# Unread matrix products on zeros in the head of a six-block attention kernel

**Profile.** How to read it: one execution, slowest core, us unless ns; L and a number is a source line. 1 busy time by engine, 2 the same in 40 slices (tenths; PEclk the granted TensorE clock), 3 DMA queues, 4 the chain that set the end, 5 groups by cost and what they waited for, 6 DMA issues and landing times.

```text
span 1187.8 us, 20011 instructions
## 1 busy us (share of the span) xinstructions
PE 1122.9 (95%) x7168; PEld 578.0 (49%) x7168; DVE 839.2 (71%) x1818; ACT 785.1 (66%) x1778; POOL 105.2 (9%) x171
## 2 busy tenths in 40 slices
PE   4799999999998999999999999989999999999897
PEld 1334443445454354554544564435455556555454
DVE  4888989856754487666576877766757767887763
ACT  3177777687665676677577757775766786676661
POOL 6110111112121010000000000000000000000000
PEclk9999999899989999999999999999999999999999
DMA  3312231303310000000000000000000000000000
GB/s 100 97 47 47 67 73 43 86 17 88 80 35 3 1 2 1 1 1 1 1 2 1 1 1 1 1 1 9 2 1 1 1 1 1 1 1 2 1 9 18
DMA packets 17481, 25.10 MB, mean 21 GB/s; under 512 B 5352, under 2 KB 9448, under 8 KB 17000
## 3 DMA queue, kind: packets, MB, share of 16 engines
q1 hardware_dynamic: 15912, 22.00, 7.2%
q0 software_dynamic: 1472, 1.82, 0.5%
HBM read 7.72 MB, written 1.05 MB: 7 GB/s over the span
## 4 chain that ended last, share of the span: by engine, by line
PE 83%; DVE 7%; ACT 6%; issue 2%; POOL 1%; DMA 1%; SPq 0%; ACTq 0%; DVEq 0%; POOLq 0%
PE ps_a L1012 14%; PE ps_o L1056 10%; PE ps_g L791 9%; PE ps_o L988 8%; PE ps_b L1026 6%; PE ps_a L967 4%; PE ps_o L1060 4%; PE ps_b L944 4%; PE ps_g L801 3%; PE ps_g L824 3%; PE ps_g L901 3%; PE ps_b L1035 2%; PE ps_g L923 2%; PE ps_a L944 2%; DVE neg L1417 2%
## 5 line engine op out<-in xcount | busy, mean ns | idle before, releaser
L1428 DVE TENSOR_REDUCE neg_max<-ps_a 128x2 f32<-128x1024 f32 (+1 forms) x192 | 207.2, 1079 | 103.5 <-PE ps_a L1012 103.3
L1132 ACT ACTIVATE p_t<-ps_a 128x512 f32<-128x512 f32 (+1 forms) x384 | 207.8, 593 | 95.4 <-PE ps_a L967 93.0
L1177 ACT ACTIVATE p_t<-ps_b 128x512 f32<-128x512 f32 x320 | 177.8, 602 | 84.3 <-PE ps_b L1026 39.1
L1012 PE MATMUL ps_a<-k,q 64*128 64x512 f32 (+1 forms) x1024 | 196.6, 480 | 2.4 <-ACT p L1156 2.4
L1156 ACT ACTIVATE p<-ps_a,neg_max 128x512 f32<-128x512 f32 x256 | 175.3, 703 | 2.7 <-DVE neg_max L1428 2.3
L1026 PE MATMUL ps_b<-ident_r,p_r 128*128 128x128 f32 x1024 | 129.5, 270 | 0.1
L1026 PEld LDWEIGHTS ps_b<-ident_r,p_r 128*128 128x128 f32 x1024 | 98.5, 141 | 60.4 <-issue 56.4
L791 PE MATMUL ps_g<-h_t,w 128*128 128x512 f32 x214 | 123.1, 658 | 4.3 <-DVE q_parts L1371 2.8
L1012 PEld LDWEIGHTS ps_a<-k,q 64*128 64x128 f32 x1024 | 75.6, 186 | 100.8 <-issue 85.2
L1056 PE MATMUL ps_o<-p_t,v 128*64 128x512 f32 x512 | 124.0, 605 | 0.0
L1439 DVE TENSOR_SCALAR p<-p,r_sum 128x512 f32<-128x512 f32 x256 | 117.4, 501 | 4.5
(11 more groups left out here) (158 smaller groups left out, 1488.4 us busy)
## 6 DMA issues: line engine op xcount, KB each, us to landing
q<-q_parts SPq DMA_DIRECT2D x128, 64.0 KB, 2.1
k<-k_parts SPq DMA_DIRECT2D x64, 64.0 KB, 2.0
w<-wimg_dram SPq DMA_DIRECT2D x2, 1024.0 KB, 5.3
k<-k_parts SPq DMA_DIRECT2D x64, 19.2 KB, 1.8
w<-wimg_dram SPq DMA_DIRECT2D x1, 1088.0 KB, 5.6
xs<-x_dram POOLq DMA_DIRECT2D x4, 256.0 KB, 4.5
out_dram<-xs SPq DMA_DIRECT2D x4, 256.0 KB, 2.2
w<-wimg_dram SPq DMA_DIRECT2D x1, 960.0 KB, 5.2
```

Of the source, the lines that this page charges most:

```text
L1012: last = pe.matmul(ps_a[:, 2 * (n % 2) + e, nk * pp:nk * pp + nk], q1[64 * e:64 * e + 64, par, pp, 128 * i:128 * i + 128], k1[64 * e:64 * ...
L1132: act.activation(p_t[0:kn, m % NPT, 2 * pp + e, :], ps_a[0:kn, bank_exp(r, n), :], ACT.Exp).then_inc(exp0_done[e], 1)
L1177: act.activation(p_t[:, 2 * par + half, :, cols], ps_b[:, half, :].rearrange("k (n q) -> k n q", n=4), ACT.Copy).then_inc(pt_copied, 1)
L1428: dve.tensor_reduce(neg_max[:, n % NR, :, 0:np_], ps_a[:, banks, 0:np_ * nk].rearrange("q e (p k) -> q e p k", p=np_), AX.X, ALU.max, nega ...
```

**Old kernel.**

| what | before |
|---|---|
| median of 3 runs | 1190.58 us (1189.2 to 1192.35) |
| profiled execution | 1189.66 us, span 1187.8 us |
| TensorE products busy | 1122.9 us, 95% of the span |
| VectorE busy | 839.2 us, 71% |
| ScalarE busy | 785.1 us, 66% |
| chain that ended last | TensorE 83%, VectorE 7%, ScalarE 6% |
| one maximum of 128x512 on VectorE (L1417), mean | 683 ns |
| granted TensorE clock, 10 to 65 us | 1.00 |
| granted TensorE clock, 330 to 335 us | 0.50 |

**Computes.**

```python
# x (4, 512, 128), context (4, 154, 96), float32
h = layernorm(x);  x = x + mha(h, h)          # layer 0: 16 heads of 8, own keys
h = layernorm(x);  x = x + mha(h, context)    # 16 heads of 8, context keys
h = layernorm(x);  x = x + gelu(h @ w1.T + b1) @ w2.T + b2
x = attn(ln(x), ln(x)) + x                    # layer 1: 16 heads of 64, own keys
x = attn(ln(x), context) + x                  # 16 heads of 64, context keys
x = geglu(ln(x)) + x
# mha, attn: softmax(q k^T * scale) v, then the output weights and bias
```

**Change tried.** VectorE clears one buffer of `p_t` ahead of its other fills. TensorE waits for that, and computes seven products of these zeros, of 512 columns each, before the waits that stand ahead of step 0. They go to the bank `ps_o`; nobody reads them, and the first real product there starts anew. In the steps below T0[0] that have maxima and no job (12 to 18, 20, 25 and 26, so ten) one more such product of 256 columns follows the maxima.

```diff
         ident_done = sem("ident_done")
+        idle_zeros = sem("idle_zeros")
...
+            def idle_product(columns):
+
+                pe.matmul(ps_o[:, 0:columns], p_t[:, 0, 0, 0:128], p_t[:, 0, 0, 0:columns], start=True, stop=True)
+
+            pe.wait_ge(idle_zeros, 1)
+            for _ in range(7):
+                idle_product(512)
             pe.wait_ge(ident_done, 5)
             pe.wait_ge(w_loaded[0], 16)
             pe.wait_ge(scale_done, 2)
...
                 if maxima_at(g):
                     maxima_scores(*maxima_at(g))
+                if maxima_at(g) and g < T0[0] and not jobs_at(2 * g) + jobs_at(2 * g + 1):
+                    idle_product(256)
...
+            dve.memset(p_t[:, 0, 0, :], 0.0).then_inc(idle_zeros, 1)
             dve.memset(zero[:], 0.0).then_inc(zero_done, 1)
```

**Predicted.** TensorE was taken to set the pace nearly throughout, its head at half speed. Savings of 2.0, about 3 and 3.5 us sum to 8.5 us, less 1.5 us: 1183.5 us predicted, range 1180 to 1187.5 us.

**Outcome.** About level: a run takes 0.2% more time than it did.

The kernel with the change takes 1193.05 us (median of 20 runs, 1189.96 to 1196.88), the kernel before 1190.87 us (20 runs, 1189.2 to 1194.74). The ratio is 1.002, 95% interval 1.0012 to 1.0029: slower by about 2.2 us, where 7 us less had been forecast. The profiled execution has a span of 1191.3 us, against 1187.8 us.

A forecast was written before the change was run, and what follows sets the result against it.

The forecast's parts named there:

- the head runs at half speed, and seven products without a gap raise the clock in time: Before step 0: 1.2 GHz held until about 65.5 us; seven products in the first 11 us raise it, ending near 11 us.
- the raised clock would hold through the head's jobs, with a fall at most in the wait before the first maxima: From 11 us on: clock stays raised, but may fall in the wait of about 2.7 us for k's transfer.
- 2.0 us up to the first maxima: Head saving: 0.9 us on each of the first q and k products, 0.2 us on the transposes.
- the fillers would raise a fallen clock again, for up to 0.5 us each: After a fall before the first maxima: the ten fillers raise the clock again, some costing up to 0.5 us each.
- The allowance of 1.5 us: Taken off the 8.5 us saving for a clock fall before the first maxima and slow fillers raising it again.
- about 8.5 us of saving in the first 65 us if the clock stays up: Sum of 2.0 us to the first maxima, about 3 us between 24 and 56 us, 3.5 us from 57 to 65.5 us.
- four steps of 2.16 us that become 1.23 us: From 57 to 65.5 us: four TensorE steps shorten at the full clock, saving 3.5 us.
- The way to the other side: Clock never rises or is lost at once; transposes 3 to 5 us later, fillers 0.5 us each, about 1199 us; slower 0.06.

**Why the prediction was wrong.**

The forecast was 1183.5 us, 7 us faster; the kernel came out about 2.2 us slower. The main cause: the clock that the seven products raise does not last until the work that it should speed up. It falls at 14.2 us, one product after the first transposes, and the ten unread products of 256 columns behind the maxima (the fillers) then run at the lower level: the third transposes come 1.9 us late (57.65 us for 55.72). With the ten fillers and without the seven products the kernel takes 1194.05 us, a ratio of 1.0021 (1.0005 to 1.0037), as much as the whole loss; with the seven products and without the fillers it measures 0.9995 (0.9981 to 1.001).

- **Right: the head runs at half speed, and seven products without a gap raise the clock in time.** They took 9.20 us and ended at 10.66 us, ahead of the transposes at 10.99 us; the transposes took 0.51 us and the q product 1.10 us, not 0.72 and 2.05.
- **Wrong, and the step that failed: the raised clock would hold through the head's jobs, with a fall at most in the wait before the first maxima.** It was taken from one idle time of 3.10 us, at 329 us of the kernel before. But the jobs leave TensorE idle 1.05 us ahead of the first q product (1.10 us) and 1.64 us behind it, and the clock fell in that second gap: the next product took 2.08 us. In two further kernels with the same start it fell even earlier, during that q product (13.2 us) and just ahead of it (12.4 us). With the gaps between the head's jobs filled by unread products the clock stayed up to 32.3 us, and the first scores came 2.1 us early, as the forecast's 2.0 us up to the first maxima had it; with the gaps left, it was 1.2 us. The kernel with these gaps filled took 1187.65 us, ratio 0.9971 (0.9955 to 0.9987). The Trainium skill says in "TensorE: Matmul & The Clock Gate", section "HAM oscillation — how this bites in real kernels", that waits for data between short bursts of matmuls bring the lower clock back for each burst. The trace agrees in the direction, with shorter gaps than the waits of 3 to 5 us that the page describes.
- **Wrong: the fillers would raise a fallen clock again, for up to 0.5 us each.** From 24 to 37 us TensorE was busy for 12.90 of 13 us and stayed at 0.50. In the slots of the first maxima scores on 64 rows alternate with a filler of 256 columns; with fillers of 512 columns the clock rose at about 29.5 us. One execution shows that rise, and why the narrower fillers do not bring it is open. So the fillers of the change were only a cost: a step of 1.87 us where VectorE's maxima set 1.2 us, 3.1 us in all by the third transposes. The allowance of 1.5 us for all this was too small. That the clock rises once TensorE's stream has no gaps was my reading of the rise at 65.5 us; these 13 us refute it.
- **Right in size, under a condition that did not hold: about 8.5 us of saving in the first 65 us if the clock stays up.** With the gaps before four later jobs filled too, the fourth transposes came 7.7 us earlier (63.02 for 70.75 us) although the clock fell once on the way, at 47.0 us, and the kernel took 1184.92 us, ratio 0.9945 (0.9919 to 0.9972). One term was added up loosely: four steps of 2.16 us that become 1.23 us save 3.7 us, where 3.5 us was taken.
- **The way to the other side was named, but too rare and mis-shaped.** The scenario "the clock is lost at once and the slow fillers cost 0.5 us each" is what happened; the seven slow products that went with it there did not, so the cost was 2.2 us and not 8. The measured 0.2% lies in the outcome "within 0.3%", which had a chance of 0.11; slower by more had 0.06.

What stays open: behind 72 us the clock falls at moments that differ from kernel to kernel. The profiled execution of the change had further falls at 72.2 and at 181.5 us. The first cost about 1.1 us (the value products right behind the fourth transposes were 1.7 us later than those of before, and the ones two steps on 2.8 us). More frequent they are not, as far as the runs show: the granted clock averaged 0.965 over the 20 runs of the change and 0.987 over 29 of the kernel before, and of that 0.022 the head makes about 0.021 by itself: its slow 51 us (14.2 to 65.4 us) are in the record of the change, while those of the kernel before are not, as they precede its first entry (an estimate from one profiled execution of each). With the fillers alone one profiled execution was 3.3 us late at 74 us and only 1.0 us late at its end, so this noise is as large as the effect.

**What to carry to other kernels.**

Products that raise the clock ahead of the work pay in full only if TensorE then stays fed (alone they put this head about 1 us ahead, with the gaps before the later jobs filled as well it was 7.7 us): look at the idle time between the first real products, and fill that before anything else. Unread products at the lower clock are a cost in every slot where TensorE is near the pace of the engine it feeds, so first ask in which state they will run. Read the level from durations as well: in the head of the kernel before, a product of 512 columns took 2.05 us, where it took 1.12 us later, and the recorded clock said 1.00 there, as it held nothing ahead of its first change.

**What the runs showed of the hardware.**

- A raised clock fell in an idle time of 1.64 us that followed one of 1.05 us and a product of 1.10 us (14.2 us); in two other kernels with the same first products it fell at 13.2 and 12.4 us. With unread products in those gaps it stayed up to 32.3 us, where it fell 0.1 us into a stop of 1.26 us; with a product of 1.13 us in that stop it was up until 47.0 us. The last step rests on one profiled execution of each kernel. A stop alone does not say whether the clock falls: in the kernel before it was up behind a stop of 1.05 us at 70.75 us, and in the change it was down behind the same stop at 72.28 us.
- A TensorE shown busy for 12.90 of 13 us, with scores on 64 rows and fillers of 256 columns, stayed at 1.2 GHz; in one execution with fillers of 512 columns the clock rose to 2.4 GHz about 5 us after the first of them. Products on zeros raised the clock and kept it up: the seven ahead of the head raised it in all five profiled kernels that have them.
- The moment of the rise varied between executions whose code was the same up to there: the lengths of the products, and the clock's record from its first change on, put it at about 7.4, 6.4, 6.0, 5.6 and 5.0 us in five profiled kernels that all begin with the seven products. The Trainium skill says in "TensorE: Matmul & The Clock Gate", section "What's actually happening", that the place of the rise varies between runs of one kernel, by half a microsecond either way. These five agree that it varies, but over 2.4 us.
